# An image block of four layers, one core: what is loaded during the first attention, and how that attention starts and ends

**Profiler page.** The page is one execution under the profiler, slowest core; times in us unless marked ns, Lnnn a source line. Parts: engine busy times, 40 slices in busy tenths (PEclk is TensorE's granted clock), DMA queues, the critical chain, the costliest instruction groups (busy, mean ns, idle before and its releaser), DMA issues. The chain is left out here.

```text
span 2730.0 us, 63987 instructions
## 1 busy us (share of the span) xinstructions
PE 2477.3 (91%) x26266; PEld 1398.2 (51%) x26266; DVE 2096.8 (77%) x2529; ACT 1598.1 (59%) x2495; POOL 301.8 (11%) x317
## 2 busy tenths in 40 slices
PE   6999999599999999999999978757898889989887
PEld 2444444355555554555566644423444465657774
DVE  7999999688988888888889864349999931028884
ACT  3011111199999999999999930325555531127882
POOL 0000000000000000000000000037677600002100
PEclk9999999799999999999999988777999999988898
DMA  5132330330101010110101021279999930010003
GB/s 190 52 136 107 119 114 31 101 106 5 46 5 46 5 45 15 36 35 16 46 5 46 7 81 55 60 245 409 406 406 401 375 129 18 23 32 3 3 3 124
DMA packets 93182, 278.69 MB, mean 102 GB/s; under 512 B 12816, under 2 KB 36640, under 8 KB 88752
## 3 DMA queue, kind: packets, MB, share of 16 engines
q0 software_dynamic: 41760, 151.55, 14.1%
q1 hardware_dynamic: 37656, 102.12, 12.4%
q10 hardware_dynamic: 13504, 21.11, 2.2%
HBM read 232.11 MB, written 38.42 MB: 99 GB/s over the span
## 5 line engine op out<-in xcount | busy, mean ns | idle before, releaser
L988 ACT ACTIVATE att_exp<-att_scores,att_affine_now 128x1368 f32<-128x1368 f32 x771 | 1035.0, 1402 | 13.1 <-PE att_scores L919 12.4
L919 PE MATMUL att_scores<-att_q_stack,att_k_stack 128*32 128x456 f16 x9276 | 820.3, 359 | 26.2 <-DMA att_k_stack<-unit_parts 17.1
L953 PE MATMUL att_pv<-att_exp,att_v_stack 128*32 128x456 f32 x4608 | 774.1, 548 | 0.2 <-issue 0.2
L1050 DVE TENSOR_TENSOR att_exp_sum<-att_exp_sum,att_exp 128x1368 f32<-128x1368 f32 x384 | 607.9, 1583 | 19.8 <-ACT att_exp L988 2.1
L919 PEld LDWEIGHTS att_scores<-att_q_stack,att_k_stack 128*32 128x32 f16 x9276 | 347.7, 96 | 396.7 <-ACT att_exp L988 211.2
L933 PE MATMUL att_pv<-att_exp_sum,att_pick 128*32 128x456 f32 x1158 | 539.6, 548 | 0.0
L402 PE MATMUL conv_pm<-conv_points,conv_w_points 128*128 128x504 f32 (+2 forms) x928 | 396.4, 587 | 0.7 <-ACT conv_stage L492 0.7
L1046 DVE TENSOR_TENSOR att_exp_sum<-att_exp 128x1368 f32<-128x1368 f32 x192 | 304.0, 1583 | 113.2 <-ACT att_exp L988 113.2
L1654 POOL DMA_INDIRECT dcn_gathered<-corner_table,corners_index x288 | 270.8, 940 | 160.5 <-issue 64.6
L402 PEld LDWEIGHTS conv_pm<-conv_points,conv_w_points 128*128 128x128 f32 x928 | 174.7, 190 | 222.4 <-issue 220.8
L1709 DVE SCALAR_TENSOR_TENSOR dcn_ps_v<-dcn_gathered,corners_weight,dcn_ps_v 128x256 f32<-128x256 f32 x576 | 238.7, 483 | 33.6 <-ACT dcn_ps_v L1666 33.3
(11 more groups left out here) (247 smaller groups left out, 2502.5 us busy)
## 6 DMA issues: line engine op xcount, KB each, us to landing
conv_w_even<-in_w_v SPq DMA_DIRECT2D x12, 960.0 KB, 4.8
att_q_stack<-unit_parts SPq DMA_DIRECT2D x36, 256.0 KB, 5.9
att_k_stack<-unit_parts SPq DMA_DIRECT2D x36, 256.0 KB, 6.7
unit_parts<-conv_stage ACTq DMA_DIRECT2D x8, 1024.0 KB, 4.0
corner_table<-off_x_turned SPq DMA_DIRECT2D x32, 256.0 KB, 4.0
conv_w_odd<-in_w_v SPq DMA_DIRECT2D x12, 640.0 KB, 5.9
conv_w_even<-in_w_k SPq DMA_DIRECT2D x12, 384.0 KB, 3.0
att_v_stack<-v_turned SPq DMA_DIRECT2D x9, 512.0 KB, 9.5
```

Source lines behind the costliest of these rows:

```text
L919: mm = pe.matmul(sc[k:k + HD, mt % 2, c, 0:QC], ks[:, s, mt * P + k:mt * P + k + HD], qs[:, s, BEGIN[nb] + c * QC:BEGIN[nb] + (c + 1) * QC ...
L953: mm = pe.matmul(pv[c * HD:(c + 1) * HD, slot, 0:QC], vs[s][:, mt, :], e[:, mt % R, c, :], start=mt == 0, stop=mt == MT - 1)
L988: act.activation(e[:, mt % R, :, :], sc[:, mt % 2, :, 0:QC], ACT.Exp, scale=rate, bias=cur[:, slot, 1:2]).then_inc(exped, 1)
L1050: dve.tensor_tensor(t, t, e[:, at + k, :, :], ALU.add).then_inc(added, 1)
```

**Old kernel.**

- time before: 2725.36 us, median of 3 runs (2718.13 to 2732.09)
- the profiled execution: 2731.78 us, its span 2730.0 us
- TensorE busy: 2477.3 us, 91% of the span
- ScalarE busy: 1598.1 us, 59%
- VectorE busy: 2096.8 us, 77%
- exponentials of the attention (L988): 771 activations, 1035.0 us busy, first at 548.5 us, last at 1595.1 us
- score matmuls (L919): 26.2 us idle before them, 17.1 us of it for a transfer
- projection's matmuls (L1199): 64, from 1623.2 to 1655.7 us
- DMA: 278.69 MB, 102 GB/s over the span

**Computes.**

```python
q, k, v = heads(q), heads(k), heads(v)            # 8 heads, 4096 pixels, 32 channels
q, k = l2n(q), l2n(k)
attn = softmax(einsum('bhnc,bhmc->bhnm', q, k) * temperature, axis=-1)
o = einsum('bhnm,bhmc->bhnc', attn, v)            # mixed values
x = x + conv1x1(o, Wproj)                         # the projection
# layers 1 to 3 (covariance gate, deformable convolution, axial attention) follow
```

**Change tried.** During the attention the kernel now also loads the projection's weights, the spreading matrix and, once the stores of the first six heads have landed, their mixed values; the projection's block loads only the mixed values of the last two heads and the denominators, and the cast of the spreading matrix waits for no transfer there. Head 0's queries and keys come in two steps: the columns that the first group and the first eight key tiles need, then the rest, then the values. ScalarE does a small exponential before its first wait for scores. The last pair of heads is written out after TensorE's loop: the last group makes no scores beyond its own, the three exponentials of these are gone, and so is the reload of head 0.

```diff
--- before.py
+++ after.py
@@ -813,9 +813,28 @@
 BEGIN = tuple(min(nb * NB, PX - NB) for nb in range(NNB))
 NG = HEADS * NNB
 SCORE_RANGE = 60.0
+Q_FIRST = PARTS * QC
+K_FIRST = 8 * P
 MT = PX // P
-def attention(nc, parts_dram, vt_dram, temp_dram, o_dram, sum_dram, ahead):
+def mixed_places():
+    places, end = [], 0
+    for j in range(NNB * PARTS):
+        begin = BEGIN[j // PARTS] + j % PARTS * QC
+        skip = max(end - begin, 0)
+        end = begin + QC
+        places.append((begin + skip, end, skip))
+    return places
+def load_mixed(sp, o, o_dram, j, first, last, sem):
+    begin, end, skip = mixed_places()[j]
+    b, at = divmod(first, HPB)
+    sp.dma_start(o[at * HD:(at + last - first) * HD, b, begin:end],
+                 o_dram[j, first:last, :, skip:QC].rearrange("h c n -> (h c) n")).then_inc(sem, 16)
+def attention(nc, parts_dram, vt_dram, temp_dram, o_dram, sum_dram, o, ahead):
@@ -850,6 +869,8 @@
         temp_loaded = n.sem("temp_loaded")
         tstep = n.sem("temp_step")
         loaded = [n.sem(f"stack_loaded{i}") for i in range(2)]
+        begun = n.sem("first_columns_loaded")
+        mixed_loaded = n.sem("mixed_loaded")
         ahead_loaded = n.sem("ahead_loaded")
         v_loaded = [n.sem(f"v_loaded{i}") for i in range(2)]
         scored = n.sem("scored")
@@ -875,12 +896,14 @@
             def _(sp):
                 sp.dma_start(temp[:, :], temp_dram).then_inc(temp_loaded, 16)
-                def load(head, s):
+                def load_columns(head, s, q_columns, k_columns, sem):
                     at = head * HD
                     for i, (a, b) in enumerate(((0, 0), (0, 1), (1, 0), (1, 1))):
                         part = slice(i * HD, (i + 1) * HD)
-                        sp.dma_start(qs[part, s, :], parts_dram[0, a, ds(at, HD), :]).then_inc(loaded[s], 16)
-                        sp.dma_start(ks[part, s, :], parts_dram[1, b, ds(at, HD), :]).then_inc(loaded[s], 16)
+                        sp.dma_start(qs[part, s, q_columns], parts_dram[0, a, ds(at, HD), q_columns]).then_inc(sem, 16)
+                        sp.dma_start(ks[part, s, k_columns], parts_dram[1, b, ds(at, HD), k_columns]).then_inc(sem, 16)
+                def load_v(head, s):
                     sp.dma_start(vs[s][:, :, :].rearrange("p m c -> p (m c)"),
                                  vt_dram[ds(head, 1), :, :].rearrange("h p n -> (h p) n")).then_inc(v_loaded[s], 16)
@@ -892,7 +915,13 @@
                     sp.dma_start(sum_dram[ds(head, 1), nb, :, :].rearrange("h c n -> (h c) n"),
                                  out[PARTS * HD:PARTS * HD + PARTS, slot, :]).then_inc(stored[slot], 16)
-                load(0, 0)
+                def load(head, s):
+                    load_columns(head, s, slice(0, PX), slice(0, PX), loaded[s])
+                    load_v(head, s)
+                load_columns(0, 0, slice(0, Q_FIRST), slice(0, K_FIRST), begun)
+                load_columns(0, 0, slice(Q_FIRST, PX), slice(K_FIRST, PX), loaded[0])
+                load_v(0, 0)
                 load(1, 1)
                 load_ahead(sp, ahead, ahead_loaded)
                 with sp.Fori(0, HEADS // 2 - 1) as hp:
@@ -900,14 +929,15 @@
                         for nb in range(NNB):
                             store(hp * 2 + s, nb, (s * NNB + nb) % 2)
                         load(hp * 2 + (2 + s), s)
+                for slot in range(2):
+                    sp.wait_ge(stored[slot], 16 * STORES * (HEADS - 2) * NNB // 2)
+                for j in range(NNB * PARTS):
+                    load_mixed(sp, o, o_dram, j, 0, HPB, mixed_loaded)
+                    load_mixed(sp, o, o_dram, j, HPB, HEADS - 2, mixed_loaded)
                 for s in range(2):
                     for nb in range(NNB):
                         store(HEADS - 2 + s, nb, (s * NNB + nb) % 2)
-                    if s == 0:
-                        load(0, 0)
-                sp.wait_ge(loaded[0], 16 * LOADS * (HEADS // 2 + 1))
-                sp.wait_ge(v_loaded[0], 16 * (HEADS // 2 + 1))
+                sp.wait_ge(mixed_loaded, 16 * 2 * NNB * PARTS)
                 sp.wait_ge(ahead_loaded, 16 * len(ahead))
                 for s in range(2):
                     sp.wait_ge(stored[s], 16 * STORES * (NG // 2))
@@ -933,19 +963,19 @@
                     pe.matmul(pv[PARTS * HD:P, slot, 0:QC], pick[:, c, :], four[:, i % TS, c, :],
                               start=i == 0 and c == 0, stop=i == FOURS - 1 and c == PARTS - 1).then_inc(totaled, 1)
-                def tiles(g, s, nb, s_next, nb_next, next_loaded=None):
+                def tiles(g, s, nb, s_next, nb_next, next_loaded=None, last=False):
                     slot = (s * NNB + nb) % 2
                     for mt in range(MT):
-                        ahead = mt + LAG
+                        ahead = min(mt + LAG, MT) if last else mt + LAG
                         if ahead == MT and next_loaded is not None:
                             pe.wait_ge(loaded[s_next], next_loaded)
-                        pe.wait_ge(exped, g * MT + (ahead - 1))
+                        pe.wait_ge(exped, g * MT + (max(ahead - 1, mt + 1)))
                         if ahead < MT:
                             scores(s, nb, ahead)
-                        else:
+                        elif not last:
                             scores(s_next, nb_next, ahead - MT)
                         if mt == 0:
                             pe.wait_ge(pv_free, g + 1)
@@ -961,13 +991,15 @@
                 pe.wait_ge(tstep, CLEARED)
                 pe.wait_ge(added, 1)
-                pe.wait_ge(loaded[0], 16 * LOADS)
+                pe.wait_ge(begun, 16 * LOADS)
                 for mt in range(LAG):
                     if mt >= 2:
                         pe.wait_ge(exped, mt - 1)
                     scores(0, 0, mt)
+                pe.wait_ge(loaded[0], 16 * LOADS)
                 pe.matmul(pv[PARTS * HD:P, 1, 0:QC], pick[:, 0, :], four[:, TS - 1, 0, :], start=True, stop=False)
-                with pe.Fori(0, HEADS // 2) as hp:
+                def pair(hp, last):
                     for s in range(2):
                         for nb in range(NNB):
                             g = hp * (2 * NNB) + (s * NNB + nb)
@@ -975,8 +1007,14 @@
                                 pe.wait_ge(v_loaded[s], hp * 16 + 16)
                             if nb < NNB - 1:
                                 tiles(g, s, nb, s, nb + 1)
+                            elif last and s == 1:
+                                tiles(g, s, nb, s, nb, last=True)
                             else:
                                 tiles(g, s, nb, 1 - s, 0, (hp + (1 + s)) * (16 * LOADS))
+                with pe.Fori(0, HEADS // 2 - 1) as hp:
+                    pair(hp, False)
+                pair(HEADS // 2 - 1, True)
                 for c in range(PARTS):
                     total(NG - 1, 1, FOURS - 1, c)
@@ -999,17 +1037,12 @@
                         exp(g, slot, mt)
                 act.wait_ge(tstep, 5)
+                act.activation(spare[:, 2:3], shift[:, 0:1], ACT.Exp)
                 body(0, 0)
                 body(1, 1)
                 with act.Fori(0, NG // 2 - 1) as i:
                     for s in range(2):
                         body(i * 2 + (2 + s), s)
-                for mt in range(LAG - 2):
-                    act.wait_ge(scored, NG * MT + mt + 1)
-                    act.wait_ge(summed, NG * MT + mt + 1 - R)
-                    act.wait_ge(added, NG * FOURS * ADDS + adds_until(mt) - R // FOUR * ADDS)
-                    exp(NG, 0, mt)
             @block.vector
             def _(dve):
@@ -1084,7 +1117,7 @@
 SEG = M1 // C
 NEWTON = 5
-def project(nc, o_dram, sum_dram, w_dram, spread_dram, X, gn):
+def project(nc, o_dram, sum_dram, o, w, spread_raw, X, gn):
@@ -1095,16 +1128,12 @@
         n = Names(nc, stack, "proj")
         NJ = NNB * PARTS
         NR = HEADS * NJ
-        w = n.sb("w", [P, CB, C])
-        spread_raw = n.sb("spread_raw", [NR, NJ * CB, P])
         spread = n.sb("spread", [NR, NJ * CB, P], F32R)
         inverse = n.sb("inverse", [NR, QC])
         inverse_high = n.sb("inverse_high", [NR, QC], F32R)
         inverse_low = n.sb("inverse_low", [NR, QC], F32R)
-        o = n.sb("o", [P, CB, PX])
         ps = n.ps("ps", [P, 2, CB, CH])
         ps_i = n.ps("ps_i", [P, 4, CH])
-        w_loaded = n.sem("w_loaded")
         total_loaded = n.sem("total_loaded")
         o_loaded = [n.sem(f"o_loaded{nb}") for nb in range(NNB)]
         inverted = n.sem("inverted")
@@ -1114,14 +1143,7 @@
         added = n.sem("added")
         units = [(j, b) for j in range(NJ) for b in range(CB)]
-        def place(j):
-            begin = BEGIN[j // PARTS] + j % PARTS * QC
-            skip = max(begin_end[-1] - begin, 0) if begin_end else 0
-            begin_end.append(begin + QC)
-            return begin + skip, begin + QC, skip
-        begin_end = []
-        places = [place(j) for j in range(NJ)]
+        places = mixed_places()
```

(29 more changed lines are left out.)

**Outcome.** Change in run time: -0.7%.

The changed kernel takes 2708.97 us (median of 7 runs, 2695.67 to 2718.43), the kernel before 2726.68 us (median of 7, 2718.13 to 2732.70). The ratio is 0.993, with a 95% interval of 0.9904 to 0.9957, which is 12 to 26 us.

A forecast was written before the change was run, and what follows sets the result against it. The prediction took ScalarE's exponentials to pace the attention between its ends, with three gaps at its ends on the path: 5 + 3.3 + 7.1 = 15.4 us, 2725.4 to 2710 us, range 2701 to 2719.

The forecast's parts named there:

- Start: Attention's start: ScalarE can start some 7 us earlier, but the seventh exponential waits for head 0's values; 5 us (3 to 7).
- ScalarE's table: Attention's start: the table, before loaded for 1.28 us after the first scores' wait, is already there when the first scores come.
- End: Attention's end: without scores nobody needs, the totals follow VectorE's last sum and end near 1596.4 instead of 1599.71: 3.3 us.
- Projection: Projection's start: cast runs at once, denominators start the chain; first matmul 6.3 us after block's start instead of 13.4: 7.1 us.
- The attention between its ends: Attention between its ends: paced by ScalarE's exponentials, which the change leaves as they are; no gain counted.
- the written-out last pair of heads: Attention's last pair of heads: TensorE might stall on the written-out code, a way to end slower; 2740 us named for slower.
- A later rise of the granted clock at the start: Attention's start: waits for values might bring the granted clock back later; if later stages drifted too, 2740 us.

**Why the prediction was right, and which of its terms were off.**

The main cause of the 17.7 us between the medians is that VectorE's and ScalarE's work at the two ends of the attention no longer waits for transfers that are not needed first: in the traces 7.0 us at the start and 7.0 us at the start of the projection, of 19.0 us by which the covariance begins earlier. With the rest of the change kept and one part undone, the start cost 4.6 to 7.0 us of the attention (1058.3 us instead of 1051.3 to 1053.7), and loading the spreading matrix in the projection's block again cost 5.3 us of the way to its first matmul (11.7 instead of 6.4). The rest came at the attention's end, 2.4 us, and from one jump of TensorE's loop that is gone, 3.0 us less 0.4 lost elsewhere.

- **Start, forecast 5 us (3 to 7), with the seventh exponential held by head 0's values.** The mechanism was right, the size too small: the first scores came at 539.9 us (forecast 540), the values landed at 548.8 (549 to 551), and the sixth exponential, not the seventh, waited for them, because TensorE's wait for the values stands ahead of the scores of the sixth tile. In the traces 7.5 us came of it from the first issue on; against the kernel with the start alone undone it was 6.4 by the sixth exponential. Two things were off. The forecast took 12.8 us from issue to landing for these values; that is the median of two transfers: head 0's alone had landed after 9.4 us, head 1's after 16.2. And the kernel before had stood still for 1.1 us at its sixth exponential, with the granted clock at 0.50, which the sum did not count; the kernels with the same start and an earlier rise of the clock did not stand still there, so this 1.1 us need not come again.
- **ScalarE's table, forecast to be there already.** True, but no gain. With the early exponential left out the sixth came 15.95 us after the first issue instead of 15.7: five exponentials and the load fit before the values. The trace's load takes 1.28 us. The Trainium skill, "ScalarE: Activation LUTs", section "What ACT_TABLE_LOAD costs", gives about 1283 ns for it, and by that number the trace agrees.
- **End, forecast 3.3 us for leaving out the surplus scores behind the last sum.** This term was mis-sized: it measured 2.3 to 2.4. I took four records that lasted 1.69 us before as the three totals after the sum. Each total leaves two records (the trace has 4608 for the 2304 matmuls with the values), so three are six records: after the change they run from 1585.21 to about 1587.7 us, 2.5 us, and the copy waits 2.58 us instead of 4.92. Before, the first of them had been hidden behind the surplus scores. With the last pair written out but the surplus scores kept, the copy still waited 4.92 us, so the gain is theirs.
- **Projection, forecast 7.1 us for a first matmul that waits only for the denominators.** Measured 7.0: first matmul 6.40 us after the first issue, forecast 6.3. That the last two heads' values come in time is true and beside the point: with all eight heads' values loaded in the projection's block the first matmul came after 6.6 us and the block took 50.0 us instead of 49.9. The spreading matrix did it.
- **The attention between its ends, forecast unchanged, and the written-out last pair of heads, named as what might make it slower.** This was the wrong way round. Each jump back to the head of TensorE's loop stopped TensorE 2.0 to 2.6 us and ScalarE 2.9 to 4.5 us. With the pair alone written out behind the loop the third of these stops went (3.0 us), and no stall came in its place. The sum lacked this gain. The Trainium skill, "Advanced Engine Details and Errata", section "Control Flow Timing", gives about 51 ns for a branch and 108 ns for one with a comparison; the measurement decides here, 2.0 to 2.6 us. The Trainium skill, "Advanced Engine Details and Errata", section "ISA Cache", gives TensorE 128 KB for instructions. The traces show instruction packets at each jump; that fetching the head of the loop anew is what takes the time fits them and is not shown.
- **A later rise of the granted clock at the start, the other way to be slower.** It did not come: the clock rose 4 to 9 us after the first scores with the new start and 8 to 11 with the old.

So the forecast sum of 15.4 us was 19.0 in the traces: 2 more at the start, 2.6 more inside the attention (3.0 for the lost jump, less 0.4 in the first 192 exponentials from the sixth on), 1 less at its end. That 2709.0 us came out so close to the forecast 2710 is in part luck: the sum lacked some 5 us at the start and inside the attention and had 1 too many at its end, and whole times of one kernel lie 15 to 23 us apart. The medians' 17.7 us lie between, and the interval of 12 to 26 us holds both.

**What to carry to other kernels.**

Where a stage starts with a long queue of transfers, find the one that the first chain of work waits for and move or shrink that one: here 0.65 MB of constants did it, and 3 MB of results loaded early did nothing. An early start is worth only as much as the next wait in line lets through, so ask of every gain which transfer would hold the following step. Count the jumps of a long unrolled loop in the pacing engine's timeline; here the regular pauses of 2.9 to 4.5 us at its period, every 261 us, were the jump itself.

**What the runs showed of the hardware.**

A jump back to the head of TensorE's long loop stops TensorE for 2.0 to 2.6 us in all 15 cases of the seven traces, and the profiles name no engine and no data transfer that it waits for. But their instruction queue moves packets of 0.02 MB. Far from a jump they come every 8.8 us or so (17 in 150 us). At each of the 15 jumps one came as the last matmuls before the stop ended and the next within 1 us of the first matmul behind it, some 3 us later. The third jump of the kernel before, GB/s in slices of 0.5 us from 1325 us on, then TensorE's first matmul behind the stop:

```profile
GB/s 0 0 0 0 0 0 0 33 0 0 0 0 0 0 0 0 0 0 0 0 0 0 0 0 33 0 0 0 0 0 33 0 0 0 0 0 0 33 0 0
...
1339.79 0.76 PE L919 MATMUL att_scores<-att_q_stack,att_k_stack 128*32 128x456 f16 x12 [2.20 <-issue]
```

That fits a fetch of the head of the loop; no experiment shows that the fetch is what takes the time.

The granted clock can fall to half behind the stop. It fell in 7 of the 15 cases, with pauses of ScalarE of 3.7 to 4.5 us, and stayed at full in 8, with 2.9 to 3.8. The kernel before in stretches about the first jump (us, busy by engine, then granted clock, DMA share, GB/s):

```profile
812.00:816.00 4.00, 1.41 (x20) 0.34 (x9) 3.13 (x2) 2.25 (x2) 0.00 (x0) 0.98 0.01 4
816.00:818.00 2.00, 1.98 (x20) 0.80 (x24) 0.00 (x0) 0.46 (x1) 0.00 (x0) 0.50 0.04 8
...
1338.00:1341.00 3.00, 1.21 (x20) 0.60 (x24) 1.35 (x1) 0.70 (x2) 0.00 (x0) 1.00 0.02 5
1341.00:1344.00 3.00, 2.78 (x41) 1.21 (x37) 1.70 (x2) 2.49 (x2) 0.00 (x0) 1.00 0.02 5
```

At the first jump the clock went from 2.4 to 1.2 GHz and the pause was 4.2 us, at the third it stayed at 2.4 GHz and the pause was 3.0. How soon the clock comes back also varied for the same work: 4 to 9 us after the attention's first scores with the new start, 8 to 11 with the old, and 8 to 11 us after the projection's first matmul.
